# Second attention and second choice of tokens cut into halves of the batch, with the second half's steps set between the expert products of the first

### What is the reference?

```python
# layer 3: attention over 64 context rows per sequence
x = x + tanh(g_xattn[1]) * xattn(layernorm(x), ctx, ctx, cell_mask, seq_mask, W_k, b_k, W_o, b_o)
# layer 4: each of 8 experts chooses 64 of the 256 tokens of each sequence
probs = softmax(einsum('ntd,de->nte', layernorm(x), gate_w))      # 16 x 256 x 8
g, m  = top_k(probs transposed to (n, e, t), 64)
h     = gelu(einsum('nekd,edf->nekf', chosen rows, w1))            # 128 -> 512
h     = einsum('nekf,efd->nekd', h, w2)                            # 512 -> 128
x     = x + tanh(g_ffn[1]) * (scatter-add of g * h at the rows m)
```

### What was edited?

The second group's results get 32 buffers of their own in place of a ring of eight (`y_last`). Layer 3's first half is followed at once by its own layer norm, logits, softmax, choice (64 rows in place of 128) and taking out; the additions of the second group are dealt out between these steps on VectorE. The second half's layer 3, logits and choice are cut into steps that all engines take between half products of the first half's experts (`beside`). The taking out of the second eight sequences no longer stands between these products: it follows them as a stage (`picks(1)`), and its normalized rows come from GpSimd.

```diff
 # PE, the experts of the first half
+            picks(0)
             pe.wait_ge(s["d_xge"], HB)
             d_up(0, 0)
             for e in range(E):
-                if e + 1 < E:
-                    d_up(0, e + 1)
-                turn(HB + e, e % 2)
-                d_down(0, e)
-                pick_tokens(HB + e, e % 2)
+                for i in range(4):
+                    if i < 2 and e + 1 < E:
+                        up_half(0, e + 1, i)
+                    elif i >= 2:
+                        down_half(0, e, i - 2)
+                    beside(4 * e + i)
+            picks(1)
 # PE, what stands between the half products
+            def beside(k):
+                if k == 3 or k == 9:
+                    c = HC + (0 if k == 3 else 2)
+                    c_tz(c)
+                    c_tz(c + 1)
+                elif k == 4 or k == 10:
...
+                    c_scores(c)
+                    c_scores(c + 1)
+                elif k == 6 or k == 12:
...
+                    c_weights(c)
+                    c_weights(c + 1)
+                elif k == 7 or k == 13:
...
+                    c_values(c)
+                    c_values(c + 1)
+                elif k == 17:
+                    pe.wait_ge(s["c_read"], CHUNKS)
+                    d_route(HC)
+                elif 17 < k < 17 + HC:
+                    d_route(HC + k - 17)
+                    d_logits(HC + k - 18)
+                elif k == 17 + HC:
+                    d_logits(CHUNKS - 1)
+                elif k == 24:
+                    d_rows(1)
+                elif k == 29:
+                    d_cols(1)
 # ACT, at k == 4, 10 and 22
+                    act.preload_act_table(ACT.Exp)
...
+                    act.preload_act_table(ACT.Gelu_apprx_tanh)
 # DVE
+            first = GT[0]
+            for c in range(HC):
+                c_max(c)
+            for c in range(HC):
+                c_add(c)
+                combine(first + c)
+            layer_norm(4, slice(0, HT))
+            dve.sem_inc(s["ln4_in"], 1)
+            normalize(4, 0, CT, "k_zd", z_of(0))
+            normalize(4, 2 * CT, CT, "k_zd", z_of(2))
+            combine(first + 4)
+            combine(first + 5)
+            shifted(0)
+            combine(first + 6)
+            gated_tokens(0)
+            combine(first + 7)
+            rows_in(0)
+            for i in range(CAP // 8):
+                eight_best(i)
+                if i in (1, 3, 5):
+                    combine(first + 8 + i // 2)
+            numbers()
+            combine(first + 11)
+            slots_in_columns(0)
...
+                elif k == 7 or k == 13:
+                    c = HC + (0 if k == 7 else 2)
+                    c_add(c)
+                    c_add(c + 1)
+                    if k == 13:
+                        layer_norm(4, slice(HT, T))
+                        dve.sem_inc(s["ln4_in"], 1)
+                elif k == 21:
+                    shifted(1)
+                elif k == 22:
+                    gated_tokens(1)
+                elif k == 24:
+                    rows_in(1)
+                    for i in range(CAP // 8):
+                        eight_best(i)
+                    numbers()
+                elif k == 29:
+                    slots_in_columns(1)
+            for b in range(HB):
+                mark(b, b % 2, free=b >= 2)
+                if 2 <= b < 6:
+                    combine(first + 10 + b)
+                if b == 5:
+                    layer_norm(3, slice(HT, T))
+                    dve.sem_inc(s["ln3_in"], 1)
             for e in range(E):
-                if e + 1 < E:
-                    mark(HB + e + 1, (e + 1) % 2, again=True)
+                for i in range(4):
+                    beside(4 * e + i)
                 keep_outputs(0, e)
+            for b in range(HB, B):
+                mark(b, b % 2)
 # POOL, the results of the second group
+                    if g == 0:
+                        if m >= RING:
+                            pool.wait_ge(s["b_add"], m - RING + 1)
+                        to, done = yg[:, m % RING, :], gathered[m % RING]
+                    else:
+                        to, done = y_last[:, m, :], last_in[m // 2]
```

More of the change, by code:

```diff
@@ L43 @@
 CW = CT * P
+HC = CHUNKS // 2
+HT = T // 2
 TURN = 8
@@ L237, in build @@
         zt2 = [area_w[:, o:o + 2 * CW].rearrange("p (u n) -> p u n", u=2) for o in (0, 6656)]
-        zt2d = area_h[:, 0:2 * CW].rearrange("p (u n) -> p u n", u=2)
-        zt_c = area_h[:, 2 * FC * SW:2 * FC * SW + 2 * CW].rearrange("p (u n) -> p u n", u=2)
+        zt2d = [area[:, o:o + 2 * CW].rearrange("p (u n) -> p u n", u=2) for area, o in ((area_h, 0), (area_w, 3072))]
+        zt_c = [area_h[:, 2048 + CW * c:2048 + CW * (c + 1)] for c in range(HC)] \
+            + [area_w[:, 2048 + CW * (c % 2):2048 + CW * (c % 2 + 1)] for c in range(HC)]
+        pt_c = [area_k[0:S, CW * c:CW * (c + 1)] for c in range(HC)] \
+            + [area_w[0:S, 3072 + CW * (c % 2):3072 + CW * (c % 2 + 1)] for c in range(HC)]
+        y_last = area_w[:, 0:2 * HT * D].rearrange("p (m d) -> p m d", d=D)
+        z_last = area_w[:, 0:HT * D].rearrange("p (t d) -> p t d", d=D)
         z_all = area_z[:, :].rearrange("p (t d) -> p t d", d=D)
@@ L272, in build @@
         gathered = [sem(f"b_gat{i}") for i in range(RING)]
+        last_in = [sem(f"b_last{i}") for i in range(GT[1])]
         got_x, got_w, kept = ([sem(f"{k}{i}") for i in range(DEEP)] for k in ("b_ld_x", "b_ld_w", "b_st"))
@@ L292, in loaded, with z_of, scores_of @@
             eng.wait_ge(s[which], 16 * LOADS[which])
+        def z_of(c):
+            rows, t = (z_all, CT * c) if c < HC else (z_last, CT * (c - HC))
+            return rows[:, t:t + CT, :]
+        def scores_of(c):
+            return c_bank[c].rearrange("p (t k) -> p t k", t=CT)[:, :, 0:S]
         block = ctx.enter_context(nc.Block())
@@ L436, in normed_again, with normed_pair @@
                 for c in chunks:
-                    for t in range(CT * c, CT * c + CT):
-                        ins = pool.tensor_scalar(z_all[:, t, :], x[:, t, :], rstd[:, 1 - n % 2, t:t + 1],
+                    for i in range(CT):
+                        t = CT * c + i
+                        ins = pool.tensor_scalar(z_of(c)[:, i, :], x[:, t, :], rstd[:, 1 - n % 2, t:t + 1],
                                                  shift[:, 1 - n % 2, t:t + 1], ALU.mult, ALU.add)
                     ins.then_inc(s[done], 1)
+            def normed_pair(b):
+                pool.wait_ge(s["d_z"], b - 1)
+                for i in range(TPB):
+                    t = TPB * b + i
+                    ins = pool.tensor_scalar(z[:, TPB * (b % 2) + i, :], x[:, t, :], rstd[:, 1, t:t + 1], shift[:, 1, t:t + 1],
+                                             ALU.mult, ALU.add)
+                ins.then_inc(s["p_again"], 1)
             def gather(g):
@@ L445, in gather @@
                     pool.wait_ge(kept[n % DEEP], nth(n, n % DEEP))
[L446 to L452, removed]
+                for m in range(2 * GT[g]):
+                    k, t = m % 2, tiles0 + m // 2
+                    if g == 0:
[4 more added lines that the diff above has]
+                        to, done = y_last[:, m, :], last_in[m // 2]
+                    pool.indirect_dma_start(out=to, out_offset=None, in_=slots_out[g],
+                                            in_offset=bass.IndirectOffsetOnAxis(ap=pos[:, k, t:t + 1], axis=0)).then_inc(done, 16)
             def masks():
@@ L484, in _ @@
             pool.wait_ge(s["ln3_in"], 1)
-            normed_again(range(0, GT[0] // CT), 3, "c_z")
+            normed_again(range(0, HC), 3, "c_z")
             gather(1)
-            pool.wait_ge(s["ln4_in"], 1)
-            pool.wait_ge(s["c_tz"], GT[0] // CT)
-            normed_again(range(0, GT[0] // CT), 4, "p_z")
+            pool.wait_ge(s["ln3_in"], 2)
+            normed_again(range(HC, CHUNKS), 3, "c_z")
+            pool.wait_ge(s["ln4_in"], 2)
+            pool.wait_ge(s["c_tz"], CHUNKS)
+            normed_again(range(HC, CHUNKS), 4, "p_z")
+            for b in range(HB, B):
+                normed_pair(b)
         @block.scalar
@@ L602, in c_pt, with d_norm @@
                 act.wait_ge(s["c_tp"], c + 1)
[L603 to L614, removed]
+                act.activation(pt_c[c], c_bank[c][0:S, :], ACT.Copy).then_inc(s["c_pt"], 1)
+            def d_norm(c):
+                if c == 1:
+                    act.wait_ge(s["ln4_in"], 1)
+                for t in range(CT * c, CT * c + CT):
+                    ins = act.activation(z_all[:, t, :], x[:, t, :], ACT.Identity, bias=shift[:, 1, t:t + 1],
+                                         scale=rstd[:, 1, t:t + 1])
+                ins.then_inc(s["k_za"], 1)
             def d_route_evac(c):
@@ L618, in d_route_evac, with d_exp @@
                 wait(act, s["r_lg"], CHUNKS + c - 1)
[L619 to L623, removed]
```

(258 more changed lines are left out.)

132 lines of the change are left out of this document (49 added, 83 removed).

### Where does the old version spend its time?

One profiled execution on the slowest core, in us unless ns is written; L12 is line 12 of the kernel. 1 busy time (PEld: TensorE's weight loads), 2 busy tenths in 40 slices (PEclk: granted clock), 3 DMA queues, 4 the chain that ended last, 5 costly groups with the idle time before them and its releaser, 6 DMA issues.

```text
span 681.4 us, 10501 instructions
## 1 busy us (share of the span) xinstructions
PE 532.3 (78%) x3618; PEld 385.1 (57%) x3618; DVE 391.6 (57%) x1073; ACT 226.0 (33%) x407; POOL 223.3 (33%) x263
## 2 busy tenths in 40 slices
PE   4168874678778999999999850278178999999997
PEld 2034542544467899999998840258143444455576
DVE  5937886578777343445775385755774332233356
ACT  0035562135322333333333330042055444333311
POOL 3599966047500771015734177140000000000000
PEclk9569997579966999999999975586579999999999
DMA  7960000001192887677876122000000000000011
GB/s 209 259 186 1 2 1 1 0 28 56 50 383 69 260 264 239 196 226 237 269 234 202 46 52 54 16 0 1 0 1 0 1 0 0 1 16 15 16 31 48
DMA packets 60808, 62.59 MB, mean 92 GB/s; under 512 B 6242, under 2 KB 52322, under 8 KB 60514
## 3 DMA queue, kind: packets, MB, share of 16 engines
q1 hardware_dynamic: 56674, 53.71, 26.1%
q0 software_dynamic: 4096, 8.40, 4.1%
HBM read 43.74 MB, written 18.35 MB: 91 GB/s over the span
## 4 chain that ended last, share of the span: by engine, by line
PE 60%; DVE 18%; POOL 11%; issue 3%; ACT 3%; DMA 3%; SPq 1%; DVEq 0%; ACTq 0%; POOLq 0%
PE bank L899 11%; PE big L889 10%; PE big L872 8%; PE bank L1064 8%; PE low L1084 4%; POOL area_k L450 2%; POOL area_z L415 2%; POOL w_down L406 2%; PE bank L842 2%; POOL x L424 1%; PE low L879 1%; PE low L1049 1%; PE bank L770 1%; DVE inv L1231 1%; PE bank L774 1%
## 5 line engine op out<-in xcount | busy, mean ns | idle before, releaser
L1274 DVE SCALAR_TENSOR_TENSOR area_h<-area_h,big 128x1024 f32<-128x1024 f32 x46 | 56.1, 1220 | 72.6 <-ACT area_h L572 72.0
L899 PE MATMUL bank<-area_w,area_h 128*128 128x128 f32 x736 | 91.6, 278 | 1.8 <-DVE area_h L1274 1.8
L450 POOL DMA_INDIRECT area_k<-slots_out,pos x64 | 60.8, 950 | 90.0 <-DMA slots_out<-area_w 66.6
L889 PE MATMUL big<-area_w 128*128 128x256 f32 x368 | 90.1, 390 | 0.0
L899 PEld LDWEIGHTS bank<-area_w,area_h 128*128 128x128 f32 x736 | 87.5, 195 | 2.3 <-DVE area_h L1274 1.2
L431 POOL DMA_INDIRECT slots_in<-area_z,pos x64 | 61.5, 961 | 81.7 <-DVE pos L1340 62.8
L572 ACT ACTIVATE area_h<-big 128x1024 f32<-128x1024 f32 x46 | 47.1, 1024 | 116.7 <-PE big L889 116.7
L889 PEld LDWEIGHTS big<-area_w 128*128 128x128 f32 x368 | 68.8, 197 | 8.0
L1064 PE MATMUL bank<-area_h,w_down 128*128 128x512 f32 x128 | 58.0, 596 | 0.0
L563 ACT ACTIVATE area_h<-big 128x512 f32<-128x512 f32 x64 | 38.2, 597 | 49.7 <-PE big L872 49.7
L1226 DVE TENSOR_REDUCE neg_max<-low 128x16 bf16<-128x1024 f32 x32 | 39.1, 1220 | 14.6 <-PE low L727 14.6
(11 more groups left out here) (206 smaller groups left out, 927.1 us busy)
## 6 DMA issues: line engine op xcount, KB each, us to landing
area_w<-in_w SPq DMA_DIRECT2D x46, 512.0 KB, 3.8
slots_in<-zero_e SPq DMA_DIRECT2D x2, 2944.0 KB, 17.4
area_w<-slots_in SPq DMA_DIRECT2D x46, 128.0 KB, 3.7
slots_out<-area_w SPq DMA_DIRECT2D x46, 128.0 KB, 3.5
x<-in_x SPq DMA_DIRECT2D x8, 256.0 KB, 5.0
w_up<-in_w_up SPq DMA_DIRECT2D x1, 2048.0 KB, 11.1
w_down<-in_w_down SPq DMA_DIRECT2D x1, 2048.0 KB, 13.5
out<-x SPq DMA_DIRECT2D x16, 128.0 KB, 1.8
```

What stands on the lines that cost most here:

```text
L450: pool.indirect_dma_start(out=yg[:, m % RING, :], out_offset=None, in_=slots_out[g], in_offset=bass.IndirectOffsetOnAxis(ap=pos[:, k, t:t ...
L889: ins = mm(big[u][:, f * SW:(f + 1) * SW], wb[:, r, f * P:(f + 1) * P], xt[:, u, :], start=True, stop=True)
L899: ins = mm(bank[2 + u][:, t * D:(t + 1) * D], hid0[:, u, f, t * P:(t + 1) * P], wb[:, r, F + f * D:F + (f + 1) * D], start=(f == 0), stop= ...
L1274: dve.scalar_tensor_tensor(hid0[:, u, :, :], hid0[:, u, :, :], 1.0, big[u][:, :].rearrange("p (f n) -> p f n", f=FC), ALU.add, ALU.mult).t ...
```

### How long did it take before?

| | |
|---|---|
| time, median of 3 | 684.86 us (684.11 to 688.05) |
| profiled execution | 683.24 us, span 681.4 us |
| busy over the span | PE 532.3, DVE 391.6, ACT 226.0, POOL 223.3 us |
| layer 3, second half of the chunks | 435.5 to 461.3 us of the span |
| routing of layer 4, choice of 64 tokens | 461.3 to 496.0 us |
| rows taken out, first eight sequences | 496.0 to 515.85 us |
| experts, first half | 515.85 to 582.66 us |
| experts, second half | 582.66 to 650.45 us |
| the rest of the giving back | 650.45 to 681.4 us |

### What did the forecast say?

TensorE was taken as bound at full clock in the products from 515.85 us. 473 + 55.4 + 23 + 10 + 20 = 581.4 us for the second half's start, against 582.66: no change; 685 us predicted, range 674 to 697.

### Faster or slower?

The kernel now needs 0.8% less time.

The kernel takes 680.71 us (median of 20 runs, 677.34 to 684.22) against 686.63 us before (median of 20, 682.99 to 688.55): ratio 0.992, 95% interval 0.9906 to 0.9933. The change makes it 0.8% faster. The profiled execution took 679.66 us with a span of 677.9 us (before: 683.24 and 681.4).

The account below looks back on a forecast made before the run.

Parts of the forecast that it names:

- the second half's steps: Among the first half's expert products: adds about 23 us of TensorE, where 1.31 an expert goes out.
- pay-back: From the experts' start to the second half: 55.4 us of products, 23 of steps, 10 of waits, 20 of taking out.
- slow products behind a wait: First half's expert products after TensorE waits: the sum 473 + 55.4 + 23 + 10 + 20 has no term for them.
- the 1.3 us that the forecast's sum left: Start of the second half: 581.4 us forecast against 582.66 before, called no change.
- Earlier start: First half's experts: start near 473 us, about 43 us earlier.
- the marks: After the first half's choice, columns and slots: begin near 446 us.
- First taking out: Ahead of the first half's experts: 19.85 us before, 27 with four combines and a layer norm there.
- Waits in the products: TensorE waits about 3 us at the second half's first routing and about 7 before the columns.
- Second taking out: Second eight sequences, behind the first half's products: becomes a stage of 18 to 20 us, 20 in the sum.
- The way to slower that was named: 7 us wait and combine-loaded VectorE lower TensorE's clock in both takings-out and products behind: 694 us; chance of slower 0.37.

### Why was the prediction right or wrong?

**What made the kernel faster.** The first half's expert products start 43.9 us earlier (counted from the second attention's first transposes), and the second half's attention, routing and choice go into gaps that the engines beside TensorE have while it multiplies. Of the 43.9 us, 21.5 are given back by longer products and 18.0 by a second taking out (the one-hot products that fetch the chosen rows) that is now a stage of its own; 4.4 us are left between the two traces, and the timed runs put it at 0.8%. The main cause is the interleaving: with the same halves, but the second half's steps in one piece behind the products, the kernel took 708.52 us, 3.4% slower than before the change. The steps then took 63 us by themselves, while between the products they add 33. The halving and the early start without the interleaving lose. The early start was not taken back by itself in any run; that it is needed follows from the sum of the stretches.

**The step that failed.** The forecast, 685 us and no change, set an earlier start of about 43 us against a pay-back of 41.6: 55.4 us of products, 23 of the second half's steps, 10 of waits and 20 for the second taking out, in place of the 66.8 that the products took before. The failed step is this pay-back, called equal to the gain: it was 39.4 us against a gain of 43.9. The mechanism was right; terms were mis-sized.

- The largest was the second half's steps, put at 23 us of TensorE: they cost about 19.7 (87.6 us from the first product to the end of the last, less 55.4 of products, 9.3 of waiting and 3.2 of slow products behind the waits). The forecast does not say what the 23 is added up from. Between waits, as in the trace before, a chunk of scores takes 1.6 us and four transposes 0.66; back to back behind products they take 1.32 and 0.44, which over four chunks of scores and eight of transposes is 2.9 us.
- The sum put the slow products behind a wait at nothing; in the profiled run they cost 3.2 us. The two errors cancel, so that the products, steps and waits together came out nearly as forecast, 87.6 us for 88.4. That is luck.
- What is left of the miss is 1.0 us in the start, 0.7 in the waits and 1.3 in the second taking out. The first and the last are no larger than what single traces of the same stretch differ by, and the 1.3 us that the forecast's sum left was too small to call no change from.

**Point by point:**

- Earlier start: forecast about 43 us, with the products beginning near 473; measured 472.88. What is saved is the wait for the fetch (410.5 to 431.6 before) and the second half's attention (431.6 to 461.3), which no longer stand ahead of the first choice; it is lessened by 8.7 us in the first taking out. That the place is met so closely is in part luck: the marks, the first step of the taking out, began at 444.30 us where 446 was forecast, and the taking out was 1.6 us longer than forecast.
- First taking out: forecast 27 us, measured 28.6. VectorE as its limit was right: with four additions and a layer norm moved behind the marks it took 19.89 us, and the kernel 670.51 us, 2.0% less than before the change.
- Waits in the products: forecast 3 + 7 us, measured 2.8 (for the first chunk from GpSimd) + 6.5 (for the choice). Right in place and size. What follows a wait was left out: TensorE's granted clock was 1.00 in the products before the change and is 0.84 and 0.73 in the two windows around the waits (a mean of its two levels, 2.4 and 1.2 GHz), and the down products behind them took 3.10 us for 1.72 and 5.25 for 3.43, 3.2 us more. The 1.4 of the first wait is not fixed: in the kernel with the additions moved the same wait of 2.8 us left the clock at 1.00 and the products at 1.72. With the step that turns the chosen numbers into columns moved behind the last products, which then fill part of the second wait, 4.8 us came off the stretch of the products, but 2.0 went back to the second taking out at a clock of 0.80; the kernel took 675.61 us. The Trainium skill, "TensorE: Matmul & The Clock Gate", Part 1, says that half rate is the default and that activity releases it. The profiled run of the changed kernel agrees, as the same product is slow behind both waits; the 1.72 in the other run shows that a wait of 2.8 us doesn't always bring the half rate.
- Second taking out: forecast 18 to 20, with 20 in the sum; measured 18.7 with the copy of the last product's result ahead of it. The 20 was read from a stretch that started at the low clock (0.83 in the mean, 19.85 us); in the profiled run after, the granted clock was 1.00 throughout. With the additions moved it was 0.91 and the stretch 19.00 us, so the shorter time is not certain either.
- The way to slower that was named, a low clock in both takings-out and the products behind them, is there in part: 0.74 in the first taking out, which was 0.83 before. It did not reach the products behind either: the first sixteen took 7.13 us, as before the change, and later ones 3.43 to 3.44 us per eight.

What stays open: the two profiled runs, aligned, differ by 4.4 us, or 0.65%, where the medians of the timed runs differ by 5.9 us. The start of the changed stretch moved by up to 2 us between profiled runs of kernels that are the same ahead of it, so single traces don't settle the rest.

### What carries over to other kernels?

When a serial chain is put between the instructions of a bound engine, price each step on that engine back to back at its high clock (a chunk of scores was 1.32 us between the products and 1.6 between waits), and allow for slow products behind each of the chain's waits: none, or 1.4 us, behind one of 2.8 us here, and 1.8 behind one of 6.5. When the sum is a small difference of large terms, its error is that of the terms, and errors may cancel, as 23 for 19.7 and 0 for 3.2 did. Look at what is loaded on the engine that paces the stretch in front: four small additions and a layer norm on VectorE, with the GpSimd work that waits for them, cost 8.7 us in the taking out and nothing beside the products. A step whose length doesn't depend on how many rows it has, as the choice (10.9 us for 64 rows, 11.0 for 128), is paid in full by each half, and wants enough work of the bound engine behind its release.

### What did the runs show of the hardware?

VectorE and GpSimd slow each other when both run scalings of on-chip rows (TENSOR_SCALAR). The timeline of the kernel after, first with VectorE idle, then in the second taking out:

```profile
528.43 1.73 POOL L468 TENSOR_SCALAR z<-x,rstd,shift 128x128 f32<-128x128 f32 x4
...
564.73 1.18 DVE L1585 TENSOR_SCALAR area_w<-token_no,slots 128x256 f16<-128x256 f32 x4
564.91 1.43 POOL L468 TENSOR_SCALAR z<-x,rstd,shift 128x128 f32<-128x128 f32 x2 [0.71 <-DVE area_m L1595]
```

Alone, GpSimd takes 0.87 us for two tiles and VectorE 1.14 for four marks (in the first taking out with the additions moved, where GpSimd was idle); together it is 1.16 to 1.43 and 1.17 to 1.30. Most of the loss is on GpSimd's side. The Trainium skill, "GPSIMD Engine Reference", § 1 Specifications, says that GpSimd shares its SBUF interfaces with VectorE, and that they contend where VectorE's instruction is in a two-port mode or has two inputs in SBUF. The trace agrees that they contend; no run here shows whether the marks are such instructions.

A table load of ScalarE, placed by hand, cost its own 1.28 us and no more. In the kernel with the steps in one piece, the chain of waits has

```profile
530.51 1.29 ACT e L624 x8
531.81 1.28 ACT L702
533.11 0.60 ACT area_w L630
```

so the load begins when the last exponential ends and the next copy begins 0.02 us after it. The timeline shows the same at 547.12 us: 1.28 us of load, and the next copy at 548.42. The Trainium skill, "ScalarE: Activation LUTs", § What ACT_TABLE_LOAD costs, adds a drain of about 1.38 us to the 1.283 of the load. No such time is in these rows, and the measurement decides: 1.28 us a load.
